# A vision tower with attention and soft expert routing: score matmuls in 32-row tiles, another order of each turn, a tree of maxima

### What is the reference?

```python
h = tok(x)                                    # 16x16 patches @ W (768 -> 192) + b, class token, + pos_embed
h = concatenate([cls_tok, h])                 # 64 images x 198 tokens x 192
h = h + attn(layernorm(h))                    # 12 heads of 16, causal, softmax, W_proj
h = h + ffn(layernorm(h))

def ffn(x):                                   # soft routing: 64 experts x 16 slots = 1024 slots
    phi_n = phi * rsqrt(sum(phi**2, 0) + 1e-6)
    logits = einsum('bmd,npd->bmnp', x, phi_n)
    D = softmax(logits, axis=1)               # over the tokens
    C = softmax(logits over all slots)        # for each token
    Xs = einsum('bmd,bmnp->bnpd', x, D)
    hdn = gelu(layernorm(Xs, g, b) @ w1 + b1) # for each expert, 192 -> 384
    Ys = hdn @ w2 + b2                        # 384 -> 192
    return einsum('bsd,bms->bmd', Ys, C)
```

### Which lines change?

- Keys are no longer laid out four times with zeros. The scores of a head are a matmul over its own 32 rows, each head in a PSUM bank of its own (banks 0 to 3), with 16 matmuls a group of four heads in place of 6. The rounded keys are written in one ScalarE instruction in place of four, and the remaining part in one VectorE instruction; GpSimd's share of that work is gone, and so is the clearing of the keys at the start.
- The queries and keys of the next image go to banks 4 and 5 (before: 0 to 2), the embedding to 4 (image 1: 6), and one routing bank changes.
- The maximum over the slots for each token (`tokpart`), one reduction over a strided view, becomes three elementwise maxima (of 4, 2 and 1 slot blocks) for all images but the last.
- The orders of a turn are new. The values of an image are now computed at the start of its own turn. The exponential for the combination moves from the middle of the next turn to the end of its own.
- Two further weight buffers exist from the start, so that the weights of six expert pairs are loaded before the images end (before: four).

```diff
-    KEPT = 4
+    OWN = 4
...
-        k_high = sbp(phase_a, "k_high", [128, GROUPS, HG, TOK], F32R)
-        k_rest = sbp(phase_a, "k_rest", [128, GROUPS, HG, TOK], F32R)
+        k_high = sbp(phase_a, "k_high", [128, GROUPS, TOK], F32R)
+        k_rest = sbp(phase_a, "k_rest", [128, GROUPS, TOK], F32R)
...
-        den = [sbp(phase_a, f"den{part}", [128, blocks, 32]) for part, blocks in enumerate(DEN_BLOCKS)]
-        rden = [sbp(phase_a, f"rden{part}", [128, blocks, 32]) for part, blocks in enumerate(DEN_BLOCKS)]
+        turned = [sbp(phase_a, f"turned{part}", [128, 2, blocks, 32]) for part, blocks in enumerate(DEN_BLOCKS)]
+        den, rden = [t_[:, 0, :, :] for t_ in turned], [t_[:, 1, :, :] for t_ in turned]
+
+        tok_four = turned[0][:, :, :, :].rearrange("p u b c -> p (u b c)")[:, 0:SJ // 2 * TOK].rearrange(
+            "p (j t) -> p j t", j=SJ // 2)
...
+        def embed_bank(i):
+
+            return 6 if i == 1 else 4
...
+                o = ps[:, 4 + j // 2, (j % 2) * TOK:(j % 2 + 1) * TOK]
                 for c in range(2):
                     n = FC + 1 - c
-                    mm = pe.matmul(ps[:, j, 0:TOK], wqk[0:n, c, j, :], xn1T[0:n, c, :], start=(c == 0), stop=(c == 1))
+                    mm = pe.matmul(o, wqk[0:n, c, j, :], xn1T[0:n, c, :], start=(c == 0), stop=(c == 1))
                 mm.then_inc(qk_ready, 1)
...
-                    pe.wait_ge(k_split_pool, pool_heads_through(i))
+
+                    wait_past(pe, PT_copied, i * GROUPS)
+                    wait_past(pe, h2_ready, i)
                 else:
 
                     pe.wait_ge(S_masked, (i * GROUPS + j) * 2)
-                for k, keys in enumerate((k_high, k_rest)):
-                    pe.matmul(ps[0:TT, 0, 0:HG * TE], qT[:, j, 0:TT], keys[:, j, :, 0:TE],
-                              start=(k == 0), stop=(k == 1))
-                for k, keys in enumerate((k_high, k_rest)):
-                    for g in range(0, HG, 2):
-                        mm = pe.matmul(ps[0:TT, 1 + g // 2, :].rearrange("p (g t) -> p g t", g=2)[:, :, 0:TOK],
-                                       qT[:, j, TT:TOK], keys[:, j, g:g + 2, :], start=(k == 0), stop=(k == 1))
+                for lo, n, qs in ((0, TE, slice(0, TT)), (TE, TOK, slice(TT, TOK))):
+                    for k, keys in enumerate((k_high, k_rest)):
+                        for g in range(HG):
+                            head = slice(32 * g, 32 * (g + 1))
+                            mm = pe.matmul(ps[0:TT, g, lo:lo + n], qT[head, j, qs], keys[head, j, 0:n],
+                                           start=(k == 0), stop=(k == 1))
                 mm.then_inc(S_ready, 1)
...
-                    pe.wait_ge(h_ready, embedded)
-                    wait_past(pe, h2_ready, i)
+                    wait_past(pe, LT_copied, 4 * i)
                 elif i < LAST:
 
+                    pe.wait_ge(qk_spread, embedded)
...
-                for g in range(HG):
-                    act.activation(head_keys(k_high, g), qk_twice[32 * g:32 * (g + 1), 1, :, :],
-                                   ACT.Copy).then_inc(k_high_ready, 1)
+                act.activation(k_high[:, :, :], qk_twice[:, 1, :, :], ACT.Copy).then_inc(k_high_ready, 1)
...
-                        dve.stream_shuffle(qk_twice[:, :, j, :], ps[:, 0:2, 0:TOK], rows_)
+                        dve.stream_shuffle(qk_twice[:, :, j, :], seg(4), rows_)
                 else:
                     dve.wait_ge(qk_ready, i * GROUPS + 3)
                     for qk, rows_ in ((0, first), (1, second)):
-                        m = dve.stream_shuffle(qk_twice[:, qk, 2, :], ps[:, 2, 0:TOK], rows_)
+                        m = dve.stream_shuffle(qk_twice[:, qk, 2, :], ps[:, 5, 0:TOK], rows_)
                     m.then_inc(qk_spread, 1)
...
-                for g in range(pool_heads(i), HG):
-                    dve.wait_ge(k_high_ready, i * HG + g + 1)
-                    sp_ = dve.tensor_tensor(head_keys(k_rest, g), qk_twice[32 * g:32 * (g + 1), 1, :, :],
-                                            head_keys(k_high, g), ALU.subtract)
-                sp_.then_inc(k_split, 1)
                 dve.wait_ge(q_high_ready, i + 1)
                 dve.scalar_tensor_tensor(out=qT[:, :, :], in0=qk_twice[:, 0, :, :], scalar=parity[:, 0:1],
                                          in1=q_high[:, :, :], op0=ALU.mult, op1=ALU.add).then_inc(q_split, 1)
+                dve.wait_ge(k_high_ready, i + 1)
+                dve.tensor_tensor(k_rest[:, :, :], qk_twice[:, 1, :, :], k_high[:, :, :], ALU.subtract
+                                  ).then_inc(k_split, 1)
...
-                                         in0=ps[0:TT, 0, 0:HG * TE].rearrange("p (g t) -> p g t", g=HG)[:, :, 0:TT],
+                                         in0=ps[0:TT, 0:HG, 0:TT],
                                          scalar=-SCALE, in1=mask[:, 0:TT].unsqueeze(1).broadcast_to([TT, HG, TT]),
                                          op0=ALU.mult, op1=ALU.add).then_inc(S_masked, 1)
                 dve.scalar_tensor_tensor(out=s[:, :, TT:],
-                                         in0=ps[0:TT, 1:3, :].rearrange("p b (g t) -> p (b g) t", g=2)[:, :, 0:TOK],
+                                         in0=ps[0:TT, 0:HG, TE:TE + TOK],
...
+                if part == 0 and i >= 1:
+
+                    dve.wait_ge(tpart_ready, min(i, LAST - 1))
...
-            return k if i == B - 1 else (6, 7, 5, 4)[k]
+            return k if i == B - 1 else (6, 7, 5, 3)[k]
...
-                if k == 3:
-
-                    pe.wait_ge(v_copied, min(i + 2, B))
+                if k == 3 and i < LAST:
+
+                    pe.wait_ge(S_masked, (i + 2) * GROUPS * 2)
...
-                pe.wait_ge(xn1T_copied, embedded)
+                pe.wait_ge(qk_spread, embedded)
...
-                dve.tensor_reduce(tok_part[:, :], LT(i)[:, :, :].rearrange("p j t -> p t j"), AX.X,
-                                  ALU.max).then_inc(tpart_ready, 1)
+                if i == LAST:
+                    dve.tensor_reduce(tok_part[:, :], LT(i)[:, :, :].rearrange("p j t -> p t j"), AX.X,
+                                      ALU.max).then_inc(tpart_ready, 1)
+                    return
+                dve.wait_ge(onT_ready, 2 * i + 1 if i < LAST - 1 else 2 * LAST + 1)
+                dve.tensor_tensor(tok_four, LT(i)[:, 0:SJ // 2, :], LT(i)[:, SJ // 2:SJ, :], ALU.max
+                                  ).then_inc(tfour_ready, 1)
+                dve.wait_ge(tfour_ready, i + 1)
+                dve.tensor_tensor(tok_four[:, 0:2, :], tok_four[:, 0:2, :], tok_four[:, 2:4, :], ALU.max
+                                  ).then_inc(ttwo_ready, 1)
+                dve.wait_ge(ttwo_ready, i + 1)
+                dve.tensor_tensor(tok_part[:, :], tok_four[:, 0, :], tok_four[:, 1, :], ALU.max
+                                  ).then_inc(tpart_ready, 1)
...
-        PE_ORDER = ["a.s0", "n.spread", "n.x3", "e.embed0", "a.s1", "e.embed1", "m.turn2", "a.s2", "m.l0", "a.p0",
-                    "m.l1", "a.p1", "m.l2", "m.l3", "a.p2", "e.turn1", "a.w0", "m.dturn", "e.q0", "e.q1", "e.q2",
-                    "a.w1", "m.x0", "m.x1", "a.proj", "m.tokmax", "e.v", "m.x2"]
-        ACT_ORDER = ["n.spread", "a.s0", "n.x3", "m.turn2", "m.before", "a.s1", "m.l0", "a.p0", "a.s2", "m.l1",
-                     "a.p1", "m.l2", "m.l3", "e.turn1", "a.p2", "m.dturn", "e.qk", "m.x0", "m.x1", "e.v", "m.x2"]
-        DVE_ORDER = ["a.s0", "n.x3", "m.norm2", "a.s1", "a.s2", "e.embed", "e.norm1", "m.slot0", "m.slot1",
-                     "m.shift1", "m.slot2", "m.shift2", "a.weigh0", "e.spread0", "e.spread1", "a.weigh1", "m.x0",
-                     "m.x1", "m.tokpart", "e.k", "m.tokmax", "a.proj", "m.x2"]
-        PE_LAST = ["a.s0", "n.spread", "n.x3", "a.s1", "m.turn2", "a.s2", "m.l0", "a.p0", "m.l1", "a.p1", "m.l2",
+        PE_ORDER = ["a.s0", "a.v", "n.x3", "a.s1", "e.embed0", "m.turn2", "e.embed1", "a.s2", "m.l0", "m.l1", "m.l2",
+                    "m.l3", "e.turn1", "a.p0", "e.q0", "e.q1", "e.q2", "a.p1", "m.dturn", "a.w0", "a.p2", "m.tokmax",
+                    "m.x0", "a.w1", "m.x1", "m.spread", "a.proj", "m.x2"]
+        ACT_ORDER = ["a.s0", "m.turn2", "a.s1", "m.l0", "m.l1", "m.l2", "m.l3", "e.turn1", "a.p0", "a.s2", "a.p1",
+                     "m.dturn", "a.p2", "e.qk", "m.spread", "m.x0", "m.x1", "m.x2", "e.v", "m.combine", "m.x3"]
+        DVE_ORDER = ["a.s0", "n.x3", "m.norm2", "a.s1", "e.embed", "a.s2", "e.norm1", "m.slot0", "m.slot1", "m.slot2",
+                     "m.shift1", "e.spread0", "m.shift2", "e.spread1", "m.tokpart", "a.weigh0", "m.tokmax", "a.weigh1",
+                     "m.x0", "e.k", "a.proj", "m.x1", "m.x2"]
...
-                elif s == "e.v":
-                    pe_att.v(pe, i + 1)
+                elif s == "a.v":
+                    pe_att.v(pe, i)
...
-                elif s == "m.before":
-                    if i >= 2:
-                        act_moe.combine(act, i - 2)
```

(75 more changed lines are left out.)

### What did one profiled run look like?

The page is one execution under the profiler, slowest core; times in us unless marked ns, Lnnn a source line. Parts: engine busy times, 40 slices in busy tenths (PEclk is TensorE's granted clock), DMA queues, the critical chain, the costliest instruction groups (busy, mean ns, idle before and its releaser), DMA issues.

```text
span 526.5 us, 9557 instructions; the slowest of 8 cores (521.8 to 526.5 us)
## 1 busy us (share of the span) xinstructions
PE 476.1 (90%) x3618; PEld 445.6 (85%) x3618; DVE 349.3 (66%) x868; ACT 248.6 (47%) x608; POOL 122.0 (23%) x134
## 2 busy tenths in 40 slices
PE   6958898999999989999979888789998899999997
PEld 6948797988888879888869787789998888998996
DVE  2575888978879789688694576875555756742321
ACT  0335386585765865848658445133332333334000
POOL 4150413413416134143161001440010210200000
PEclk8977899999999999999997999899999999999999
DMA  8410000231401401312018715489999999979211
GB/s 217 137 46 2 1 1 3 60 108 31 114 27 46 123 18 45 109 32 92 1 46 220 247 46 186 144 280 292 269 290 287 295 294 293 283 202 286 88 54 35
DMA packets 20038, 70.40 MB, mean 134 GB/s; under 512 B 2392, under 2 KB 12744, under 8 KB 15800
## 3 DMA queue, kind: packets, MB, share of 16 engines
q1 hardware_dynamic: 19032, 68.57, 44.8%
q10 hardware_dynamic: 960, 1.22, 0.9%
HBM read 51.08 MB, written 6.08 MB: 109 GB/s over the span
## 4 chain that ended last, share of the span: by engine, by line
PE 45%; DMA 25%; DVE 15%; ACT 6%; issue 6%; POOL 1%; SPq 1%; DVEq 0%; ACTq 0%; POOLq 0%
DMA ein<-ys 17%; PE ps L1381 8%; PE ps L805 6%; DMA cys<-ys 6%; PE ps L747 5%; PE ps L393 4%; PE ps L468 4%; DVE tok_part L903 3%; ACT S L548 3%; DMA phiT<-in_phiT 3%; PE ps L454 3%; PE ps L422 2%; PE ps L779 2%; PE ps L433 2%; DVE ys L1347 2%
## 5 line engine op out<-in xcount | busy, mean ns | idle before, releaser
L1299 ACT ACTIVATE hid<-ps,b1T 128x128 f32<-128x128 f32 x192 | 53.1, 375 | 96.4 <-PE ps L1287 52.7
L548 ACT ACTIVATE S<-S,mn 99x99 f32<-99x99 f32 x192 | 61.9, 409 | 25.6 <-DVE mn L647 25.6
L1287 PE MATMUL ps<-wbuf,hid 128*128 128x192 f32 x384 | 66.5, 330 | 0.1
L1287 PEld LDWEIGHTS ps<-wbuf,hid 128*128 128x128 f32 x384 | 63.1, 193 | 0.5 <-issue 0.3
L1255 PE MATMUL ps<-xs,wbuf 128*128 128x128 f32 x384 | 50.2, 280 | 4.4 <-issue 4.4
L1255 PEld LDWEIGHTS ps<-xs,wbuf 128*128 128x128 f32 x384 | 45.7, 191 | 8.0 <-issue 6.0
L1347 DVE COPY ys<-ps 128x384 f32<-128x384 f32 x32 | 17.8, 558 | 49.6 <-DMA ein<-ys 38.6
L747 PE MATMUL ps<-xn2T,phiT 96*128 96x198 f32 x256 | 48.8, 339 | 0.6 <-ACT xn2T L512 0.6
L805 PE MATMUL ps<-xn,E 99*128 99x193 f32 x256 | 46.8, 330 | 1.9 <-ACT E L839 1.2
L709 POOL TENSOR_TENSOR k_rest<-qk_twice,k_high 32x594 fp32r<-32x594 f32 x22 | 29.5, 1342 | 69.1 <-ACT k_high L527 68.0
L747 PEld LDWEIGHTS ps<-xn2T,phiT 96*128 96x128 f32 x256 | 43.9, 194 | 1.0 <-ACT xn2T L512 0.8
(11 more groups left out here) (124 smaller groups left out, 881.3 us busy)
## 6 DMA issues: line engine op xcount, KB each, us to landing
wbuf<-in_w SPq DMA_DIRECT2D x32, 1152.0 KB, 11.2
ein<-xs SPq DMA_DIRECT2D x32, 192.0 KB, 2.9
wbuf<-in_xT SPq DMA_DIRECT2D x8, 594.0 KB, 6.3
combine_scratch<-Td SPq DMA_DIRECT2D x6, 792.0 KB, 4.9
CT_all<-combine_scratch SPq DMA_DIRECT2D x6, 792.0 KB, 7.7
ein<-ys SPq DMA_DIRECT2D x24, 193.0 KB, 8.6
cys<-ys SPq DMA_DIRECT2D x8, 193.0 KB, 8.5
out<-h_all SPq DMA_DIRECT2D x8, 148.5 KB
```

The lines of the kernel that those rows point to most:

```text
L548: p = act.activation(s, s, ACT.Exp, bias=mn[:, t, n:n + 1], scale=-1.0)
L1287: mm = pe.matmul(ps[:, out_bank(p), u * EMB:(u + 1) * EMB], hid[p % 2][:, u, c, :], ew2[p % NW][:, u, c, :], start=(c == 0), stop=(c == HC ...
L1299: g = act.activation(hid[p % 2][:, u, m, :], ps[:, hidden_bank(p, u), m * 128:(m + 1) * 128], ACT.Gelu, bias=b1T[:, m, 2 * p + u:2 * p + u ...
```

### How long did it take before?

| | before |
|---|---|
| time, median of 3 runs | 527.32 us (524.65 to 553.71) |
| profiled execution: time, span | 528.25 us, 526.5 us |
| TensorE matmul busy | 476.1 us, 90% |
| VectorE busy | 349.3 us, 66% |
| ScalarE busy | 248.6 us, 47% |
| GpSimd busy | 122.0 us, 23% |
| DMA | 70.40 MB, mean 134 GB/s |
| chain that ended last | TensorE 45%, DMA 25%, VectorE 15%, ScalarE 6% |

### What was predicted before the run?

It took the image stage as bound mostly by TensorE's queue, broken by waits for ScalarE and VectorE, and the expert stage by DMA. 3.5 us over about seven turns, 24 us, from 527.3 gave about 503 us, range 488 to 520.

### Did it help?

Faster: a run takes 2.7% less time than it did.

| | before | after |
|---|---|---|
| time, median | 527.11 us (4 runs, 524.65 to 553.71) | 512.76 us (4 runs, 510.98 to 528.85) |
| profiled execution: time, span | 528.25, 526.5 us | 510.98, 509.2 us |
| TensorE matmul busy | 476.1 us | 463.7 us |
| VectorE busy | 349.3 us | 331.7 us |
| ScalarE busy | 248.6 us | 233.0 us |

The ratio of after to before is 0.9732, with a 95% interval of 0.9678 to 0.9785: 14.4 us faster by the medians. Two disturbed runs, 553.71 us before and 528.85 us after, are left out of the ratio. The two profiled executions differ by more, 17.3 us: that of before took 528.25 us, that of after, at 510.98 us, is the fastest of its runs.

A forecast was written before the change was run, and what follows sets the result against it.

The forecast's parts named there:

- A turn would lose 3.5 us: Image stage: all the changes together take 3.5 us from a turn of 34.87 us, leaving near 31.4 us.
- Row tiles would save 1 to 2 us a turn if heads overlap: Scores on TensorE: wide matmuls cost about 3.2 us a turn; if heads in different rows overlap, 1 to 2 us go.
- The other way that the forecast named: Scores: 48 row tiles don't overlap, 4.8 us for 3.2, VectorE sets pace; turn 1.5 us longer, about 538 us; slower: chance 0.08.
- The shorter token maximum would bring 1 to 2.5 us a turn: Token maximum, 2.92 us on the chain: shorter as a tree and ahead of other TensorE work, it saves 1 to 2.5 us.
- The tree would take 1.9 us: Token maximum as a tree of 792, 396 and 198 elements: 1.9 us, estimated from 0.97 us for a 792-element step.
- Moving the exponential would bring 1 us a turn: Combination's exponential, 1.41 us before the attention's exponentials, moves to the end of the turn: about 1 us saved.
- Earlier logits and queries fill TensorE while ScalarE works: Image turns: logits and queries issued earlier occupy TensorE during ScalarE's work; no size of their own was given.
- About seven turns would gain: Image stage: the 3.5 us a turn is gained in about seven turns, 24 us in all.
- Six weight pairs early would bring nothing: Expert stage, bound by DMA: the two further early weight pairs load while DMA was not full; nothing counted for them.

### Why was the prediction right in direction and short in size?

The main cause of the gain: the five middle turns of the image stage went from 34.85 to 31.36 us, 17.4 us in all, because TensorE, which sets their pace, has 1.6 us less work a turn (32.4 to 30.8 us busy) and is idle 1.85 us less (2.45 to 0.6 us). About 3 us of that are given back before the first image's residual (the sum of its attention and its input, which comes near the end of a turn), where TensorE's clock drops. The forecast was 24 us, 527.3 to 503; measured were 14.4 us, 527.11 to 512.76 us.

- **A turn would lose 3.5 us: right (3.5), though not for all the reasons given.** Two of the three terms with a price, the shorter token maximum (1 to 2.5 us) and the exponential's move (1 us), were worth nothing in the new order. The earlier logits and queries, which had no price, go with the 1.85 us of idle time that went. So the sum held by luck.
- **Row tiles would save 1 to 2 us a turn if heads overlap: right, 1.6 us.** A group's scores went from 1.08 us on the chain to 0.54. With all score matmuls issued twice, each second pass took 0.36 us more; the 1.08 us so added to a turn lengthened it by 1.0, and the kernel took 519.61 us. TensorE's time there counts nearly in full. Wide matmuls were not put back by themselves. The other way that the forecast named, row tiles that do not overlap and take 4.8 us a turn, did not come: three groups take 1.6 us. The Trainium skill, "TensorE: Matmul & The Clock Gate", section "Measured speedup vs the span model", gives 3.07 times for four row tiles of 512 columns; here, with 100 and 198 columns, a group as it stands in the kernel is 2.0 times as fast as the wide matmuls (1.08 to 0.54). A repeated pass, at 0.36 us, would be 3.0 times, but the wide matmuls were not repeated to compare.
- **The shorter token maximum would bring 1 to 2.5 us a turn: wrong in cause.** The wait for it, 4.8 us in 4.5 turns, did go. But with the single 3.0 us reduction put back in the new place the kernel took 513.43 us and its turn stayed at 31.3 us. The place did it: the maximum now stands before VectorE's wait for TensorE's weighing, which shrank from 1.45 to 0.39 us when the reduction took 3.0 us again, and the transposes that need it come later in TensorE's queue.
- **The tree would take 1.9 us: right, but only where the change puts it.** In the new kernel it takes 0.97 + 0.57 + 0.37 us. The estimate was read off an instruction with one of its inputs in PSUM; the tree has both in SBUF. In the kernel before, the tree alone took 4.2 us, and the kernel 547.61 us, 3.6% slower. There GpSimd subtracts keys at that moment, and the changed kernel has taken this work from it. That this is what keeps the tree short is read from the traces; no run put GpSimd's subtraction back into the changed kernel.
- **Moving the exponential would bring 1 us a turn: wrong in the new order.** With it back ahead of the attention's exponentials the kernel took 513.15 us, the turn unchanged. All four steps of the routing logits now stand on TensorE before the first probabilities, so ScalarE has time; there it waits for TensorE, 15.2 us in five turns of the changed kernel. What the move would give in the old order was not tried.
- **Earlier logits and queries fill TensorE while ScalarE works: borne out, in kind.** With the queries alone put behind all three turns of the probabilities, TensorE waited 5.3 us a turn, its clock fell to 0.88, and the kernel took 569.84 us. Row tiles and banks were the new ones in that run, so these alone do not remove the waits. But that order waits more than the kernel before did, and how much of the 1.85 us each single move is worth was not isolated; that the waits for the probabilities (3.4 + 1.5 us in 4.5 turns) and the maximum (4.8) are gone is read from the traces.
- **About seven turns would gain: the step that failed most.** Five turns gain 3.5 us on every core, 17.4 us of the 24 forecast. The turn ahead of them gains on six cores (29.7 us, where the eight cores took 32.0 to 33.7 before), but takes 32.8 us on two, the slowest among them. The last turn is 1.4 us shorter on the slowest core, but by the median core 1.6 us longer (31.8 against 30.2): on the six cores where it takes 31.8 to 31.9 us the clock was 0.74 at 255 to 275 us, on the other two 0.91 (before, at 270 to 290 us, 0.83 or 0.91). Why it is lower there was not tried.
- **The start was left out.** In the first turn the new order lets TensorE stand idle from about 35 to 43 us (it waits for the next image's normalized rows, whose transposes come ahead of the first probabilities), and for some 4 us more in the waits up to 61 us. On the slowest core its granted clock is 0.54 at 35 to 50 us and 0.50, the level of 1.2 GHz, at 60 to 70 us; between them, at 50 to 60 us, it is 0.99. In the kernel before it was 0.60 and 0.97. The first residual came 3.0 us later than before (median core). With filler matmuls in the gap and in two of the waits, the clock was 0.90 and 1.00 in those stretches, the second residual came 4.4 us earlier by the median core (8.3 us on the slowest), and the kernel took 506.37 us.
- **Six weight pairs early would bring nothing:** from the last residual to the end 2.6 us went (227.0 to 224.4 on the slowest core), where single cores of the changed kernel lie between 219.6 and 226.1. Whether the two pairs did that was not tried.

### What carries over to other kernels?

Count a gain per turn only for the turns that are full, and price the first and the last by themselves: there a new order can open gaps, and here TensorE's clock was near half behind them. When a wait on the chain goes, test whether the instruction became shorter or merely moved; here two of the parts that were priced as gains could be undone at no cost. A sum that comes out right does not show that its terms are. The price of a VectorE instruction with both inputs in SBUF has to be read from a moment when GpSimd is as busy as it will be in the new place: here it was 1.9 or 4.2 us.

### What did the runs show of the hardware?

- A VectorE elementwise maximum with both inputs in SBUF took 0.97, 0.57 and 0.37 us (792, 396, 198 elements) with GpSimd idle, and 1.18, 1.64 and 1.35 us while GpSimd ran three subtractions, which themselves took 4.96 us in place of 4.13. The reduction, which has one input, took 2.98 us beside the same subtractions and 3.0 us without them. The Trainium skill, "SBUF — State Buffer", section "Who interferes with whom", says that a VectorE instruction with two SBUF inputs contends with a GpSimd instruction that reads SBUF, and that one with a single input does not; the traces agree, with these numbers.
- Small waits came with a lower clock, and so with more than their length: with 5.3 us of waiting a turn, against 0.6, the granted clock was 0.88 and the same 284 matmuls took 5.0 us longer, though no wait was longer than 2.2 us; with 2.4 us a turn in the kernel before the clock was 1.00. Behind a wait of 2.5 us for the tree the clock was 0.57 for 3.6 us.
- A second pass of sixteen 32-row score matmuls right behind the first added 0.36 us, where one pass among other work takes 0.54: 0.18 us of the 0.54 did not come a second time.
